# Reordering the routing, the attention input and the z projection of a hybrid layer stack, with the step sizes made inside the scan's block

## The chip, the cores and the metric

The kernel runs on one NeuronCore of a Trainium2 chip. The metric is device time of one execution in microseconds; lower is better. Before the change the median of three runs is 1391.19 us (1390.96 to 1392.72). A core has five engines with a queue of instructions each: TensorE (PE, matrix products and transposes), VectorE (DVE), ScalarE (ACT), GpSimd (POOL) and SyncE (SP, which only starts DMA transfers here). Each runs its own program in order; semaphores are all that binds them.

## The reference

Four parts in a row, each added to its input, on x of 4 sequences x 1024 tokens x 128 channels:

```python
x = x + mamba(layernorm(x))      # z, xBC, dt = split(u @ W_in.T); conv of 4 taps, silu
                                 # dt = softplus(dt + dt_bias); A = -exp(A_log)
                                 # h = h*exp(dt*A) + dt*x*B ; y = C.h + D*x   (a scan over 1024 tokens)
                                 # y*silu(z), RMS norm, @ W_out.T
x = x + ffn(layernorm(x))        # a shared expert, and the best 2 of 12 experts, weighted by a softmax over 2
x = x + attention(layernorm(x))  # 16 heads of 8, qkv = x @ attn_w.T + attn_b; masked softmax over keys; out_w
x = x + ffn(layernorm(x))        # the same ffn once more
```

What the change touches: `dt` and the decays `exp(dt*A)` that are summed from it; `z`; the layernorms; the choice of the two experts (`logits`, `top_k`) with the tables that send each token to a slot of its experts; and `q`, `k`, `v`.

## The kernel before

The 4096 tokens are 32 tiles of 128, a tile's tokens on the 128 partitions. A step is GROUP = 4 tiles; the routing goes in rounds of ROUND = 2 steps, four rounds in all. The program is a row of blocks. In a block each engine has its own function; a block starts on all engines when the one before is over on all. No scheduler orders anything: the order on an engine is the order in the code, and semaphore counts are written by hand.

The blocks, and the names in the profile's rows: mamba inputs and scan (`m_`), routing 1 (`f1r_`), experts 1 (`f1e_`), attention input (`aq_`), attention groups (`ag_`), routing 2 (`f2r_`), experts 2 (`f2e_`).

**Mamba inputs** (`mamba_inputs`). Per step DVE normalises four tiles into `h`, TensorE transposes them into `pT` (L279), ScalarE copies `pT` twice (`hTs` L248 for the next product, `hT` L249 for the scan), TensorE multiplies with the columns of z and dt into the one `pZ` of four banks (L285), ScalarE takes silu of z (L252) and copies dt (`dtx`, L253). After the eighth step comes the chain of step sizes: DVE L207 to L235, ScalarE L256 to L264, three products with triangular and full matrices on TensorE (L293). The softplus is written with Abs, Exp and Ln; ScalarE loads a table of coefficients when it goes from one function to another.

**Scan** (`mamba_scan`). Its prologue runs seven projections (L409) through `pX`; ScalarE copies (L492) and scales (L494) each; DVE does the three other taps of the convolution on six (L577); then decays (L428, L515) and the first score product on DVE (L587).

**Routing** (`ffn_route`, run twice, as f1 and f2). Round q: DVE adds the residual (L1013 or L1016) and takes mean and variance, ScalarE takes the standard deviation (L946), writes the normalised `h` (L955), TensorE transposes it (L863), ScalarE copies it to `hT` (L960), TensorE makes the logits (L871), DVE adds their bias (L1037). Only in f2 TensorE first transposes the attention's result (L847), ScalarE copies it (L941) and TensorE projects it (L855); DVE's residual adds that. After the rounds DVE chooses two experts for all 32 tiles (twelve ops, L1075 to L1083), TensorE counts how many earlier tokens chose each (L917, L919), DVE makes places from it, and then four portions of tables: `at_tile` (L1119), `at_place` (L1121) on DVE, `token_at` on POOL (L830) and ScalarE (L990), and a product of the two, the map (L931). From the map DVE makes rows and sources (`row_f`, L1126 to L1130), by which POOL gathers the tokens of the experts. The shared expert (`hidden`, L892, L900) is slipped in between: its part 0 stands between the logits and the counts on TensorE.

**Attention input** (`attn_qkv`). Per step DVE adds the experts' results (L1416), takes the moments, normalises (L1584); TensorE transposes (L1667), ScalarE copies (`hTs` L1647), TensorE makes q and k (`pQ`, L1672) and v (L1675). q and k are kept as a sum of three bf16 parts: ScalarE copies `pQ` to `full` (L1652) and to part 0 (L1653), DVE subtracts (`rest`, L1590), ScalarE casts to part 1 (L1643), DVE subtracts again (part 2, "lows", L1603), and SP stores the parts (`put_parts`, L1536); the block ends when the last ones have landed.

## Time and profile before

| | us |
|---|---|
| median of three runs | 1391.19 |
| profiled execution | 1390.23 |
| its span | 1388.5 |
| mamba inputs | 0 to 53.4 |
| scan, start to first score product | 53.9 to 78.6 |
| routing 1 | 239.4 to 322.2 |
| attention input | about 531 to 621 |
| attention groups | 621.5 to 1066.3 |
| routing 2 | 1066.9 to 1159.0 |
| TensorE busy | 1141.0 (82%) |
| DVE busy | 974.1 (70%) |
| ScalarE busy | 858.9 (62%) |
| POOL busy | 587.3 (42%) |

The time outside the span (1.7 us) is start and end of the program. Shares of the whole span mix stages with different limits; the touched stages have to be read one by one, by which engine waits for which. Times of rows are counted from the span's start.

### The profile page before, as it was taken

What the parts mean: (1) busy time and instruction counts of PE and PEld (TensorE: products, weight loads), DVE (VectorE), ACT (ScalarE), POOL (GpSimd) and SP (SyncE); (2) the same over time, 40 slices, a digit from 0 to 9 for tenths busy, and PEclk for the clock granted to TensorE, in tenths of its full rate; (3) what the DMA queues carried; (4) which work ended last, traced back from release to release, by engine and by line L of the source; (5) the groups of instructions that cost most, each with busy time, mean ns of one, the idle gap of its engine ahead of it and who ended that gap; (6) DMA issues with size and microseconds to landing.
All of it is one profiled execution on the core that took longest, in us unless ns stands there. A gap on an engine that the chain in (4) does not pass through costs nothing. (4 is left out here: it accounts for less than half of the span.)

```text
span 1388.5 us, 34386 instructions
## 1 busy us (share of the span) xinstructions
PE 1141.0 (82%) x9744; PEld 797.5 (57%) x9745; DVE 974.1 (70%) x2270; ACT 858.9 (62%) x2031; POOL 587.3 (42%) x662
## 2 busy tenths in 40 slices
PE   4599997677999994546998998979998686999991
PEld 3257775557999992322333333433333656999991
DVE  4477784785666666859896997969971375666666
ACT  4579885525666663431786886868887524666660
POOL 0057786225777771102221222212222225777771
PEclk9789999587999996665998998989999787999996
DMA  4000000250111113851112111211200160111116
GB/s 115 0 1 1 0 1 1 89 201 30 51 52 51 49 50 111 241 190 25 26 37 41 26 28 36 39 27 28 48 5 2 53 237 24 51 51 51 49 53 191
DMA packets 80996, 81.95 MB, mean 59 GB/s; under 512 B 15890, under 2 KB 65682, under 8 KB 80886
## 3 DMA queue, kind: packets, MB, share of 16 engines
q1 hardware_dynamic: 64790, 55.35, 14.3%
q0 software_dynamic: 10240, 21.52, 5.3%
q10 hardware_dynamic: 5856, 3.67, 0.9%
q8 instruction: 62, 1.02, 0.3%
q14 instruction: 48, 0.39, 0.1%
HBM read 51.20 MB, written 29.23 MB: 58 GB/s over the span
## 5 line engine op out<-in xcount | busy, mean ns | idle before, releaser
L2101 DVE TENSOR_REDUCE ag_cand<-ag_pM 128x8 f32<-128x1024 f32 (+2 forms) x288 | 339.2, 1221 | 49.4 <-PE ag_pM L1928 24.3
L2057 ACT ACTIVATE ag_Pt<-ag_pS 128x512 f32<-128x512 f32 x576 | 309.6, 600 | 92.7 <-PE ag_pS L1946 86.7
L1946 PE MATMUL ag_pS<-a_q,a_k 51*128 51x512 bf16 (+3 forms) x768 | 189.4, 339 | 9.7 <-issue 8.6
L1920 PE MATMUL ag_pM<-a_k,a_q 48*128 48x128 bf16 (+3 forms) x1152 | 175.2, 292 | 22.5 <-PEq L1479 10.6
L1986 PE MATMUL ag_pO<-ag_Pt,a_vg 128*32 128x256 f32 (+2 forms) x2304 | 184.6, 398 | 6.8 <-issue 6.4
L1875 POOL TENSOR_SCALAR_AFFINE_SELECT ag_Pt<-ag_Pt 128x512 f32<-128x512 f32 (+1 forms) x96 | 75.6, 789 | 240.8 <-ACT ag_Pt L2057 239.6
L708 POOL DMA_INDIRECT f_xg<-h_rows,f_source x152 | 147.8, 972 | 58.9 <-issue 43.6
L1946 PEld LDWEIGHTS ag_pS<-a_q,a_k 51*128 51x128 bf16 x768 | 56.7, 95 | 139.0 <-ACT ag_Pt L2057 111.6
L1986 PEld LDWEIGHTS ag_pO<-ag_Pt,a_vg 128*32 128x32 f32 x2304 | 49.2, 109 | 76.0 <-issue 51.7
L1920 PEld LDWEIGHTS ag_pM<-a_k,a_q 48*128 48x128 bf16 x1152 | 65.4, 98 | 45.9 <-DVE ag_cand L2101 29.1
L1374 DVE SCALAR_TENSOR_TENSOR f2e_act_r<-f2e_pA,f2e_w,f2e_gl 128x128 f32<-128x128 f32 x228 | 66.0, 345 | 35.3 <-ACT f2e_gl L1328 35.2
L1240 POOL DMA_INDIRECT results<-f2e_yb,f_row x76 | 76.0, 1000 | 30.6 <-issue 21.7
L1240 POOL DMA_INDIRECT results<-f1e_yb,f_row x76 | 75.5, 993 | 31.2 <-issue 21.9
L1374 DVE SCALAR_TENSOR_TENSOR f1e_act_r<-f1e_pA,f1e_w,f1e_gl 128x128 f32<-128x128 f32 x228 | 66.0, 345 | 32.0 <-ACT f1e_gl L1328 31.0
L645 POOL TENSOR_TENSOR m_ma<-all_le,m_a 128x512 f32<-128x512 f32 x32 | 33.4, 1046 | 85.5 <-SPq L301 53.1
L1289 PE MATMUL f2e_pY<-f_We,f2e_act_r 128*128 x456 | 65.2, 279 | 4.2 <-DVE f2e_yb L1383 2.6
L1289 PE MATMUL f1e_pY<-f_We,f1e_act_r 128*128 x456 | 65.2, 279 | 4.1 <-DVE f1e_yb L1383 2.5
L1328 ACT ACTIVATE f2e_gl<-f2e_pG,f2e_w 128x128 f32<-128x128 f32 x228 | 66.7, 362 | 1.6 <-PE f2e_pG L1262 1.5
L1328 ACT ACTIVATE f1e_gl<-f1e_pG,f1e_w 128x128 f32<-128x128 f32 x228 | 66.7, 362 | 1.6 <-PE f1e_pG L1262 1.5
L1262 PE MATMUL f1e_pG<-f1e_xT,f1e_w 128*128 128x128 f32 x456 | 64.3, 278 | 0.0
L1262 PE MATMUL f2e_pG<-f2e_xT,f2e_w 128*128 128x128 f32 x456 | 64.1, 277 | 0.0
L1262 PE MATMUL f1e_pA<-f1e_xT,f1e_w 128*128 128x128 f32 x456 | 64.0, 277 | 0.0
(348 smaller groups left out, 2584.5 us busy)
## 6 DMA issues: line engine op xcount, KB each, us to landing
f_W<-in_We SPq DMA_DIRECT2D x8, 1152.0 KB, 10.3
qk_parts<-aq_part SPq DMA_DIRECT2D x14, 384.0 KB, 3.2
a_q<-qk_parts SPq DMA_DIRECT2D x28, 192.0 KB, 3.6
a_k<-qk_parts SPq DMA_DIRECT2D x28, 192.0 KB, 4.2
f_We<-in_We SPq DMA_DIRECT2D x8, 576.0 KB, 11.4
all_big<-results SPq DMA_DIRECT2D x16, 256.0 KB, 3.2
f2e_back<-results SPq DMA_DIRECT2D x16, 256.0 KB, 5.5
qk_parts<-aq_part SPq DMA_DIRECT2D x14, 256.0 KB, 3.4
```

Of the source, the lines that this page charges most:

```text
L708: nc.gpsimd.indirect_dma_start(sh.xg[j % UNROLL][:], None, sh.h_dram, bass.IndirectOffsetOnAxis(ap=sh.source[:, j:j + 1], axis=0)).then_in ...
L1240: nc.gpsimd.indirect_dma_start(sh.results, bass.IndirectOffsetOnAxis(ap=sh.row[:, j:j + 1], axis=0), yb[j % 2][:], None).then_inc(y_out[j ...
L1262: t = nc.tensor.matmul(p[:, k, :], w1[u][:, m * P:(m + 1) * P], xT[s][:], start=True, stop=True)
L1289: t = nc.tensor.matmul(pY[:, 0:D], act_r[s][:, k, :], sh.We2[:, ds(e, 1), k, :].rearrange("p a d -> p (a d)"), start=(k == 0), stop=(k == ...
L1328: t = nc.scalar.activation(gl[s][:, k, :], pG[s][:, k, :], ACT.Gelu, bias=w[:, BE1 + k:BE1 + k + 1])
L1374: t = nc.vector.scalar_tensor_tensor(act_r[s][:, k, :], pA[s][:, k, :], w[:, BE1 + KR + k:BE1 + KR + k + 1], gl[s][:, k, :], ALU.add, ALU. ...
L1875: nc.gpsimd.affine_select(diag, diag, pattern, ALU.is_ge, zero, base=0, channel_multiplier=-1).then_inc(masked, 1)
L1920: t = nc.tensor.matmul(pM[p][:, r, at * P:(at + count) * P], q[s][rows, j, qt * P:(qt + 1) * P], k[s][rows, j, first * P:(first + count) * ...
L1946: return nc.tensor.matmul(out[:, at * P:at * P + n], k[s][lanes, j, kt * P:(kt + 1) * P], q[s][lanes, j, tiles.start * P:tiles.stop * P], ...
L1986: t = nc.tensor.matmul(pO[32 * h:32 * h + 32, cols[0] * P:cols[1] * P], vg[s][:, key, h, :], src[:, at * P:at * P + n], start=first, stop= ...
L2057: nc.scalar.activation(Pt[u % UNIT_SLOTS][:, r, :], pS[slot][:], ACT.Exp, scale=SCALE).then_inc(s_taken, 1)
L2101: nc.vector.tensor_reduce(out, src, AX, ALU.max).then_inc(m_taken, 1)
```

## The change

In short: (1) pZ becomes two halves with a silu and a dt copy each, and the `hTs` copy goes, TensorE reading `hT`; (2) the chain of step sizes moves to the prologue of the scan's block, spread among its projections, taps and copies; (3) the routing's rounds are reordered on ScalarE and TensorE, with the projection of f2 two rounds ahead; the choice and the counts are made for 24 tiles first and then for 8; the tables come in another order, and what doesn't need the map is done ahead of the wait for it; (4) in the attention input the normalising goes from DVE to ScalarE, `full` goes (two ops read `pQ` itself), `pQ` is doubled, v is one op in place of four; the last step's stores are issued by the next block, which also has the wait for them.

```diff
 def mamba_inputs
-                    for j in range(GROUP):
-                        t = nc.tensor.matmul(pZ[:, j, 0:D_INNER + SSM_HEADS], hTs[:, 1 - s, j * P:(j + 1) * P],
...
+                    for half in range(2):
+                        pe.wait_ge(dt_ready, max(2 * n - 3 + half, 0))
+                        for j in range(GROUP // 2):
+                            tile = (n - 1) * GROUP + half * (GROUP // 2) + j
+                            t = nc.tensor.matmul(pZ[half][:, j, 0:D_INNER + SSM_HEADS], hT[:, tile * P:(tile + 1) * P],
...
 def mamba_scan, tensor
-            for j in range(ITEMS_AHEAD):
+            for j in range(CONV_CHUNKS):
                 in_proj((j // NB, j % NB, j // NB % 2))
-            pe.wait_ge(far_ready, 1)
+            pe.wait_ge(sp_dve, 10)
+            for k, lhsT in enumerate((sh.le, sh.gt, sh.ones)):
+                nc.tensor.matmul(cumulated[k], lhsT[:], sh.a[:].rearrange("p t h -> p (t h)"),
...
+            for j in range(CONV_CHUNKS, ITEMS_AHEAD):
+                in_proj((j // NB, j % NB, j // NB % 2))
+            pe.wait_ge(far_ready, 2)
+            pe.wait_ge(cum_exp, 3)
             decays((0, 0, 0))
 def mamba_scan, scalar
+            pre_copy((0, 0, 0))
+            act.wait_ge(sp_dve, 1)
+            nc.scalar.activation(sp_e[:], dtx, ACT.Abs).then_inc(sp_act, 1)
...
+            nc.scalar.activation(sp_e[:], sp_e[:], ACT.Exp, scale=-1.0).then_inc(sp_act, 1)
+            nc.scalar.activation(sh.A_neg[:], sh.A_neg[:], ACT.Exp).then_inc(sp_act, 1)
+            pre_copy((0, 1, 0))
+            act.wait_ge(sp_dve, 2)
+            nc.scalar.activation(sp_l[:], sp_w[:], ACT.Ln).then_inc(sp_act, 1)
+            for m in range(2, CONV_CHUNKS):
+                pre_copy((0, m, 0))
+            silu(0, 0)
+            pre_copy((1, 0, 1))
...
 def ffn_route, tensor
-            for q in range(ROUNDS + 1):
-                if AFTER_ATTENTION and q < ROUNDS:
-                    comb_transpose(2 * q)
-                    comb_transpose(2 * q + 1)
-                    residual(2 * q)
-                    residual(2 * q + 1)
...
+            if AFTER_ATTENTION:
+                both(comb_transpose, 0)
+                both(residual, 0)
+                both(comb_transpose, 1)
+                both(residual, 1)
+                both(comb_transpose, 2)
+            for q in range(ROUNDS):
+                both(h_transpose, q)
+                both(logits, q)
+                if AFTER_ATTENTION and q + 2 < ROUNDS:
+                    both(residual, q + 2)
+                if AFTER_ATTENTION and q + 3 < ROUNDS:
+                    both(comb_transpose, q + 3)
...
+            pe.wait_ge(route, ROUTE_FIRST)
+            counts(0, FIRST_CHOSEN)
             shared(0)
-
             pe.wait_ge(route, ROUTE_TAKEN)
...
+            counts(FIRST_CHOSEN, TILES).then_inc(counts_psum, 1)
 def ffn_route, scalar
+            for q in range(ROUNDS):
+                deviations(q)
                 if q >= 1:
-                    h_copy(2 * q - 2)
-                    h_copy(2 * q - 1)
-                if q < ROUNDS:
-                    deviations(q)
-                    normalised(2 * q)
-                    normalised(2 * q + 1)
+                    both(h_copy, q - 1)
+                both(normalised, q)
+                if AFTER_ATTENTION and q + 2 < ROUNDS:
+                    both(comb_copy, q + 2)
+            both(h_copy, ROUNDS - 1)
 def ffn_route, vector
                 if q >= 1:
+                    if q == ROUNDS:
+                        choose(0, FIRST_CHOSEN)
                     biased_logits(2 * q - 2)
                     biased_logits(2 * q - 1)
+            choose(FIRST_CHOSEN, TILES)
...
+        TABLES = (("tile", 0), ("place", 0), ("tile", 1), ("tile", 2), ("place", 1), ("tile", 3), ("place", 2), ("place", 3))
...
 def attn_qkv, scalar
...
                 if known(n, 1, STEPS + 1):
-                    act.wait_ge(rest_ready, n)
+                    act.wait_ge(rest_ready, n * 2)
                     nc.scalar.copy(part[1 - s][:, :, 1, :], rest[1 - s][:]).then_inc(mid_ready, 1)
                 if known(n, 0, STEPS):
+                    act.wait_ge(rstd_done, n * 2 + 2)
+                    act.wait_ge(hT_psum, less(n, 1))
+                    for j in range(GROUP):
+                        nc.scalar.activation(h[:, s, j, :], x_new[s][:, j, :], ACT.Identity, scale=rstd[s][:, j:j + 1],
+                                             bias=shift[s][:, j:j + 1]).then_inc(h_ready, 1)
+                    nc.scalar.copy(X[:, ds(n * GROUP, GROUP), :], x_new[s][:]).then_inc(x_kept, 1)
...
-                        nc.scalar.activation(full[s][:, w, :], pQ[w][:], ACT.Identity, bias=bqk[:, w:w + 1]).then_inc(high_ready, 1)
-                        nc.scalar.activation(part[s][:, w, 0, :], pQ[w][:], ACT.Identity, bias=bqk[:, w:w + 1]).then_inc(high_ready, 1)
+                        nc.scalar.activation(part[s][:, w, 0, :], pQ[s][w][:], ACT.Identity, bias=bqk[:, w:w + 1]).then_inc(high_ready, 1)
 def attn_groups, sync
+            put_parts(sp, sh, BATCH - 1, 1)
             put_max(0, 0)
+            for s in range(2):
+                sp.wait_ge(sh.parts_out[s], BATCH * OUTS)
             groups(sp, body)
```

FIRST_CHOSEN is 24, the tiles of the first three rounds; `both(stage, q)` calls a stage for the two steps of round q. In the attention input's DVE program `rests` now has two ops, one for q and one for k, that add the bias to `pQ` and subtract part 0, and `normalise` is replaced by `scales` (reciprocal, and one small op for the shift).

Three places in the order of an engine. ScalarE in the rounds of routing 1 before (std is the deviation, h the normalised rows, f_hT<-pT the copy of transposed h):

```order
L946 ACTIVATE f1r_std<-f1r_var,all_eps 128x8
L955 ACTIVATE f1r_h<-all_X,f1r_shift,f1r_rstd 128x128 x8
L960 COPY f_hT<-f1r_pT 128x512 x2
L946 ACTIVATE f1r_std<-f1r_var,all_eps 128x8
L955 ACTIVATE f1r_h<-all_X,f1r_shift,f1r_rstd 128x128 x8
L960 COPY f_hT<-f1r_pT 128x512 x2
L946 ACTIVATE f1r_std<-f1r_var,all_eps 128x8
```

and now:

```order
L967 ACTIVATE f1r_std<-f1r_var,all_eps 128x8
L976 ACTIVATE f1r_h<-all_X,f1r_shift,f1r_rstd 128x128 x8
L967 ACTIVATE f1r_std<-f1r_var,all_eps 128x8
L981 COPY f_hT<-f1r_pT 128x512 x2
L976 ACTIVATE f1r_h<-all_X,f1r_shift,f1r_rstd 128x128 x8
L967 ACTIVATE f1r_std<-f1r_var,all_eps 128x8
L981 COPY f_hT<-f1r_pT 128x512 x2
```

The copy of round q's h stood ahead of the deviation of round q+1; now the deviation comes first.

TensorE in the rounds of routing 2 before (pH<-ident,big transposes the attention's result, pH<-Wo,cT projects it, pT transposes h, pY are the logits):

```order
L847 MATMUL f2r_pH<-all_ident,all_big 128x128 x8
L855 MATMUL f2r_pH<-all_Wo,f2r_cT 128x128 x8
L863 MATMUL f2r_pT<-all_ident,f2r_h 128x128 x8
L871 MATMUL f2r_pY<-all_Wr,f_hT 128x12 x8
L847 MATMUL f2r_pH<-all_ident,all_big 128x128 x8
L855 MATMUL f2r_pH<-all_Wo,f2r_cT 128x128 x8
L863 MATMUL f2r_pT<-all_ident,f2r_h 128x128 x8
L871 MATMUL f2r_pY<-all_Wr,f_hT 128x12 x8
```

and now:

```order
L859 MATMUL f2r_pH<-all_ident,all_big 128x128 x8
L867 MATMUL f2r_pH<-all_Wo,f2r_cT 128x128 x8
L859 MATMUL f2r_pH<-all_ident,all_big 128x128 x8
L867 MATMUL f2r_pH<-all_Wo,f2r_cT 128x128 x8
L859 MATMUL f2r_pH<-all_ident,all_big 128x128 x8
L875 MATMUL f2r_pT<-all_ident,f2r_h 128x128 x8
L883 MATMUL f2r_pY<-all_Wr,f_hT 128x12 x8
L867 MATMUL f2r_pH<-all_Wo,f2r_cT 128x128 x8
L859 MATMUL f2r_pH<-all_ident,all_big 128x128 x8
L875 MATMUL f2r_pT<-all_ident,f2r_h 128x128 x8
L883 MATMUL f2r_pY<-all_Wr,f_hT 128x12 x8
```

Two projections and three transposes stand ahead of the first h; in a round the logits now come ahead of the projection.

TensorE behind the rounds of routing 1 before (pH<-hT,Ws is the shared expert's part 0, taken are the counts):

```order
L871 MATMUL f1r_pY<-all_Wr,f_hT 128x12 x8
L892 MATMUL f1r_pH<-f_hT,all_Ws 128x512 x4
L917 MATMUL f1r_pT<-f1r_taken,all_le_bf 128x396
L919 MATMUL f1r_pT<-f1r_taken,all_ones_bf 128x384
L919 MATMUL f1r_pT<-f1r_taken,all_ones_bf 128x372
```

and now, at the end of the first counts:

```order
L934 MATMUL f1r_pT<-f1r_taken,all_ones_bf 128x120
L934 MATMUL f1r_pT<-f1r_taken,all_ones_bf 128x108
L906 MATMUL f1r_pH<-f_hT,all_Ws 128x512 x4
L931 MATMUL f1r_pT<-f1r_taken,all_le_bf 128x108
L934 MATMUL f1r_pT<-f1r_taken,all_ones_bf 128x96
L934 MATMUL f1r_pT<-f1r_taken,all_ones_bf 128x84
```

The shared expert's part 0 stood ahead of all counts; now it stands behind those of 24 tiles and ahead of the rest.

## Rows read from the trace of the kernel before

**Rows 1.** The page, clock granted to TensorE in 40 slices of 34.7 us
```profile
PEclk9789999587999996665998998989999787999996
```

**Rows 2.** Timeline of the mamba inputs (start, us, engine, line, op, [idle before <-releaser])
```profile
35.13 1.99 PE L285 MATMUL m_pZ<-m_W_inT,m_hTs 128*128 128x260 f32 x8 [0.93 <-ACT m_dtx L253]
...
36.96 0.60 PE L279 MATMUL m_pT<-all_ident,m_h 128*128 128x128 f32 x4
...
38.50 1.99 PE L285 MATMUL m_pZ<-m_W_inT,m_hTs 128*128 128x260 f32 x8 [0.94 <-ACT m_dtx L253]
```

**Rows 3.** Timeline, from the step sizes to the first score of the scan
```profile
45.01 0.29 DVE L207 TENSOR_TENSOR m_dtx<-m_dtx,m_dt_bias 128x128 f32<-128x128 f32 x1 [11.71 <-ACT m_dtx L253]
...
53.94 3.75 PE L409 MATMUL m_pX<-m_hT,m_W_inT 128*128 128x512 f32 x4 [1.45 <-PEq L118]
...
78.58 0.69 DVE L587 TENSOR_TENSOR m_M<-m_decay,m_pT 128x512 f32<-128x512 f32 x1 [1.51 <-ACT m_xB L509]
```

**Rows 4.** Timeline of the first routing, third round to the counts
```profile
262.08 3.18 ACT L955 ACTIVATE f1r_h<-all_X,f1r_shift,f1r_rstd 128x128 f32<-128x128 f32 x8 [0.47 <-DVE f1r_shift L1032]
...
266.29 3.43 PE L871 MATMUL f1r_pY<-all_Wr,f_hT 128*128 128x12 f32 x16
...
268.82 0.30 ACT L946 ACTIVATE f1r_std<-f1r_var,all_eps 128x8 f32<-128x8 f32 x1 [1.70 <-DVE f1r_var L110]
...
277.50 0.55 DVE L1075 TENSOR_REDUCE f1r_top<-f1r_L 128x32 f32<-128x384 f32 x1
...
277.57 5.85 PE L892 MATMUL f1r_pH<-f_hT,all_Ws 128*128 128x512 f32 x8 [0.35 <-issue]
...
284.80 2.93 PE L919 MATMUL f1r_pT<-f1r_taken,all_ones_bf 128*128 128x384 bf16 x32
```

**Rows 5.** Timeline of the first routing, tables and map
```profile
293.80 1.43 DVE L1119 TENSOR_TENSOR f1r_at_tile<-all_tile_no_bf,f1r_slot_at 128x1216 bf16<-128x1216 bf16 x1
...
308.03 3.13 POOL L830 TENSOR_TENSOR f1r_token_at<-f1r_at_tile,all_choice_no 128x1216 bf16<-128x1216 bf16 x1 [5.11 <-DVE f1r_at_tile L1119]
...
309.60 2.84 DVE L1119 TENSOR_TENSOR f1r_at_tile<-all_tile_no_bf,f1r_slot_at 128x1216 bf16<-128x1216 bf16 x1
...
318.01 0.24 DVE L1126 SCALAR_TENSOR_TENSOR f1r_row_f<-f1r_pT,all_spare 128x76 f32<-128x76 f32 x1 [4.44 <-PE f1r_pT L931]
```

**Rows 6.** Timeline of the attention input, one step, and its end
```profile
593.36 1.23 DVE L1590 TENSOR_TENSOR aq_rest<-aq_full,aq_part 128x1024 f32<-128x1024 f32 x1 [1.06 <-ACT aq_part L1653]
...
594.62 1.04 ACT L1643 CAST aq_part<-aq_rest 128x1024 bf16<-128x1024 f32 x1 [0.69 <-DVE aq_rest L1590]
...
595.88 1.07 PE L1667 MATMUL aq_pT<-all_ident,aq_h 128*128 128x128 f32 x4 [2.69 <-DVE aq_h L1584]
...
596.99 0.58 ACT L1647 COPY aq_hTs<-aq_pT 128x512 f32<-128x512 f32 x1 [1.32 <-PE aq_pT L1667]
...
597.62 3.78 PE L1672 MATMUL aq_pQ<-aq_hTs,all_Wqk 128*128 128x512 f32 x4 [0.68 <-ACT aq_hTs L1647]
...
602.74 1.23 DVE L1590 TENSOR_TENSOR aq_rest<-aq_full,aq_part 128x1024 f32<-128x1024 f32 x1 [0.93 <-ACT aq_part L1653]
...
613.75 1.22 DVE L1603 TENSOR_TENSOR aq_part<-aq_rest,aq_part 128x1024 bf16<-128x1024 f32 x1 [0.32 <-ACT aq_part L1643]
...
621.59 0.61 PE L1920 MATMUL ag_pM<-a_k,a_q 48*128 48x128 bf16 x8 [10.62 <-PEq L1479]
```

**Rows 7.** Timeline of the second routing, rounds
```profile
1074.62 0.30 ACT L946 ACTIVATE f2r_std<-f2r_var,all_eps 128x8 f32<-128x8 f32 x1 [3.94 <-DVE f2r_var L110]
...
1089.88 3.78 PE L855 MATMUL f2r_pH<-all_Wo,f2r_cT 128*128 128x128 f32 x16 [2.58 <-ACT f2r_cT L941]
...
1095.16 1.96 PE L871 MATMUL f2r_pY<-all_Wr,f_hT 128*128 128x12 f32 x16 [0.24 <-ACT f_hT L960]
...
1102.32 0.69 DVE L1013 TENSOR_TENSOR all_X<-all_X,f2r_pH 128x512 f32<-128x512 f32 x1 [4.96 <-PE f2r_pH L855]
...
1106.50 0.30 ACT L946 ACTIVATE f2r_std<-f2r_var,all_eps 128x8 f32<-128x8 f32 x1 [0.61 <-DVE f2r_var L110]
```

More of the change, by code:

```diff
@@ L630, in _ @@
                                         ALU.mult).then_inc(wn_ready, 1)
[L631 to L634 removed]
+            taps(4)
+            dve.wait_ge(cum_exp, 3)
+            nc.vector.tensor_tensor(w_state, w_state, dt, ALU.mult).then_inc(sp_dve, 1)
+            taps(5)
+            assert ITEMS_AHEAD - 1 == 6
             steps(dve, step)
@@ L1517, in attn_qkv @@
         v_ready = sem("v_ready")
-        parts_out = [sem(f"parts_out{s}") for s in range(2)]
         fill_ready = sem("fill_ready")
@@ L1587, in rests @@
             def rests(n, s):
-                dve.wait_ge(high_ready, n * 4 + 4)
+                dve.wait_ge(high_ready, n * 2 + 2)
                 dve.wait_ge(mid_ready, less(n, 1))
-                nc.vector.tensor_tensor(rest[s][:], full[s][:], part[s][:, :, 0, :], ALU.subtract).then_inc(rest_ready, 1)
+                for w in range(2):
+                    nc.vector.scalar_tensor_tensor(rest[s][:, w, :], pQ[s][w][:], bqk[:, w:w + 1], part[s][:, w, 0, :],
+                                                   ALU.add, ALU.subtract).then_inc(rest_ready, 1)
```

379 lines of the change are left out of this document (178 added, 201 removed).

## The prediction

> **What bounds the kernel now.** The page's slices come first: TensorE's granted clock, 5 tenths in the slice of routing 1, 5 to 6 around the attention input, 7 to 8 in routing 2, 9 nearly everywhere else [rows 1]. The kernel is a row of blocks that start only when the one before is over on all engines, so a gain in one block moves all later blocks, and nothing is won across a border. The attention groups and the two expert blocks, most of the span, are not touched. The touched places are the mamba inputs and the start of the scan, the two routings, and the projection of the attention input. I read the timeline of each, looking for the op whose end everybody waits for.
>
> - Mamba inputs: a step of four tiles takes 3.37 us (35.13 to 38.50), while TensorE works 1.99 + 0.60. The rest is a wait for ScalarE's copy of dtx out of the one pZ [rows 2]. Then a serial chain for the step sizes runs from 45.01 on, TensorE idle but for three short products, and the scan's block starts at 53.94; its first score product ends the prologue at 78.58 [rows 3].
> - Routing 1: DVE sets the pace of the rounds (7.5 us each). Its biased logits of round q-1 come right behind the deviation op of round q and find their logits done: the copy of h, the products (3.43 us at the low clock) lie in DVE's shadow [rows 4].
> - Routing 2 has the same rounds at 10.6 us each (1074.62 to 1106.50, three rounds), with DVE idle 5 us a round behind the projection of the attention result, which waits for ScalarE's copy [rows 7].
> - The end of both routings is a string: choose, counts, tables, map. Last comes the map, waiting for POOL's token table, then row_f on DVE, which stood 4.44 us [rows 5].
> - Attention input: a step takes 9.38 us (593.36 to 602.74) and DVE waits only 0.93 of it: it is DVE's own work that bounds [rows 6].
>
> **The change, part by part** (in us, against the profiled execution: 1390.23, span 1388.5 and 1.7 around it; the median of the runs, 1391.19, is 1.0 above, so that I add 1.0 at the end).
>
> 1. Mamba inputs. With pZ in two halves and two silus and copies, TensorE need not wait: a step becomes 1.99 + 0.60 + 0.05 = 2.65. ScalarE has less than before (one copy of pT of two is gone). Seven steps x 0.72 = 5.0; the last silu and copy cover half a group, about 1 more (estimate). **-6**, bounds -3 (half of the wait stays) and -7 (all of the 0.93, seven times, and the tail).
> 2. The step-size chain goes from between the blocks into the prologue of the scan: 53.94 - 45.01 = 8.9, less 0.5 for ending and starting a block, which stays: **-8.4**. There it is not free. The prologue takes 78.58 - 53.94 = 24.6; DVE gets some 11 small ops (0.29 each by the first of the chain, about 3.3), ScalarE five more functions, and the three cumulative products come ahead of three projections. What hides them is that the convolution's taps wait for ScalarE anyway; what does not hide is ScalarE, which is the busier one here. By hand along the new order the first score falls 27.0 after the block's start: **+2.4**. Bounds: -2 (the projections, 3.75 for four, run at the high clock since the gap before them is shorter) and +8.9 (the chain as serial as it was). Together with 1: **-12**.
> 3. Routing 1, rounds. On ScalarE the copies of h(q-1) now stand behind the deviations of q. Behind these wait the logits on TensorE, and for them DVE's biased logits, which hold the residuals of round q+1 on DVE's queue. The logits of q-1 now end at deviation + 0.3 + copy 0.6 + 3.43 = +4.4, DVE goes on at +4.7 instead of +1.1: 3.6 lost a round, in two rounds that come before the last deviation: it moves from 268.82 to 276.0. This cover (logits in DVE's shadow) is given up here.
> 4. Routing 1, choice. Choose over 24 tiles (12 ops; over 32 tiles they take 0.6 each with the wait, from 277.50 to the counts before 284.80) takes 5.8 and starts at 280.7, hiding the last round's copies and logits: to 286.5. The second choose, 8 tiles, 12 x 0.28 = 3.4 (estimate), lies beside TensorE. The counts of 24 tiles start at 286.5; those of 32 took 2.93, so 2.8 to 5.6 here, I take 4.4 (low clock at first). Only then shared(0), which lay beside choosing before (5.85 from 277.57), stands in the path: with the clock up after the counts I take two thirds of it, 3.9, bounds 2.9 and 5.85; then 0.6 for the last counts. They end at 295.5 against 287.7: **+8**, bounds +2 and +10.
> 5. Tables, both routings. From the first table (293.80) to row_f (318.01) 24.2. DVE's second tile table now comes before the shared op that waits for TensorE, so POOL's next token table starts earlier; past, expert and gate move into the wait for the map (row_f's 4.44). POOL's op takes 3.13 beside a place table; I read this as 1.1 of the place table and 2.05 of its own. DVE's and POOL's ops one after another, 4 x (1.4 + 1.1 + 2.05) = 18.2; behind them the last map, 2.4 (row_f's wait of 4.44 less POOL's 2.05), and 1.1 of hand-overs: 21.7. **-2.5** each, bounds 0 and -4.1 (POOL and DVE beside each other), and -0.5 at the start of the experts' block, whose gathers need the source alone.
>
> The tile table of portion 3, issued at 309.60, took 2.84 against 1.43; POOL's op beside it ended at 311.16 (308.03 + 3.13), and from there to the table's end at 312.44 it is 1.28, a table's plain time [rows 5]. The Trainium skill, "SBUF — State Buffer", section "Who interferes with whom", says why: DVE and GpSimd share one port pair under an exclusive lock, whoever starts first keeps it for the whole instruction. By that rule the four pairs stay serial and the reorder gives -2.5; without it, -4.1. The row agrees with it.
>
> 6. Attention input. DVE loses the normalising (1.11), has two rest ops of 0.7 (as its add of 128x512 out of PSUM, 0.69 [rows 7]) instead of one of 1.23, one small op more, values in one op: about 7.7 of work instead of 9.38 - 0.93 = 8.45. But ScalarE's order becomes mid(n-1), h(n), hTs(n), part(n), and rest(n) needs part(n): one closed ring. Round it: rests 1.4, mid 1.04, h on ScalarE 1.6 (eight took 3.18 in routing [rows 4]), transposes 1.07, hTs 0.58, products to the last part 4.5 (5.1 in the rows, with one copy `full` less in between), hand-overs 0.4: **10.6** against 9.4. Before, h came from DVE beside the mid copy. All products at the high clock would make it 8.5; then DVE's own work with its hand-overs is next, some 8.5 too. Seven rings x 1.2 = +8.4; since the longer rings also hold waits for loads that the shorter ones showed, I take **+6.5**, bounds -6 (7 x -0.9) and +13 (7 x 1.8, all at the low clock with ScalarE's copy of X in the ring). At the end the block no longer waits for its last stores: the first score of the next block comes at 621.59, while the last lows end at 614.97; 0.6 for the border, less 0.7 for the longer tail: **-5.3**. The six stores move to the head of the next block's SP program, ahead of the first store of maxima, which has to wait for a whole group's maxima anyway. Part 6: **+1**.
>
> 7. Routing 2, rounds. Two projections are done ahead, so DVE's wait for them goes, and the ring of part 3 comes in: deviation(q), h copy, logits (1.96 at the high clock, 3.43 at the low [rows 4, 7]), then the projection of round q+1 (2.9 to 3.8), adds and statistics 2.5. First round 5.0 (no projection to wait for, DVE's own 4.2 by 1102.32 to 1106.50 and its start), the next two 8.5 to 10.8 and 8.5 to 11.9 (transposes of h behind the projection). Last deviation 1074.62 + 22 to 27.7, I take 1098.7 against 1106.50. From there the choice: 4.7 (or 2.9) + 5.8 + 4.4 + 3.9 + 0.8 = 19.6 against 18.9 in both routings before. **-7**, bounds -12 and +1; tables and gathers -3: **-10**.
>
> Sum: -12 + 8 - 3 + 1 - 10 = -16. 1390.2 - 16 = 1374.2, with the 1.0: **1375**.
>
> **Rivals.**
> - A, the rings turn at the high clock. For: TensorE's logits take 1.96 in routing 2 already, and denser rounds leave it less idle. Against: routing 1 shows 3.43 in all its rounds. Then logits stall DVE 2.1, not 3.6, routing 1 costs +1 (with tables), attention goes at 8.5 a step (-6 - 5), routing 2 -15: -12 + 1 - 11 - 15 = -37; half of that step from the forecast, as clocks mix, -27: 1364.
>
> The Trainium skill, "Perfetto Trace Analysis", section "Optimizing Scalar/DVE Operations", says that offloading from a saturated DVE to Scalar may make sense. By it part 6 is a gain, -11 in place of +1, the sum 1363. DVE waits only 0.93 of 9.38 in a step, which speaks for it; no run here shows the ring.
>
> - B, slower: the low clock in every new wait. Place: the rings of routing 1, routing 2 and attention, where TensorE now stands in each turn. Price: routing 1 +10, routing 2 0, tables -1 each, attention 10.8 a step without making up the result load, +8; inputs -9 (cold projections in the prologue): +7, 1398. It decides when the attention's step passes 10.8 and shared(0) keeps 5.85 behind the counts. For: pQ took 3.78 in the rows. Against: its parts must all come to their bound.
> - C, it does less than it says: routing 2's rounds gain nothing (their projections stay late behind the logits, 0 - 3), the rest as forecast: -12 + 5 + 1 - 3 = -9, and with attention half way to its upper bound (+3): -6, 1385. For: 3, 4 and 6 all add waits to rounds that had none; against: DVE's 4.96 in each round of routing 2 is there to be won.
>
> **Numbers.** Forecast 0.6, A 0.2, C 0.12, B 0.08. The range takes in A's half way and C: 1363 to 1386; the forecast's own is 1367 to 1383. A change under 0.2% (2.8 us) can't be told from none: faster 0.87, same 0.06 (between C and B), slower 0.07.
>
> **What would show it.** Right: pZ products without waits for dtx, scan's block at 39.5; first score 27 later; in routing 1 DVE waiting 3 to 4 us for pY in each round, shared(0) behind the counts; row_f waiting under 2 us; attention steps of 10 to 11 with DVE idle behind part; routing 2's rounds at 5, then 9 to 10, without a wait for pH. Wrong: logits at 1.96 in routing 1, attention steps under 9, a scan prologue over 30, or the next block's first products waiting for its loads.

## The result and the profile after

The median after is 1360.24 us (1356.49 to 1361.48, four runs), beside 1391.08 for the kernel before on the same chip: ratio 0.9773, 95% interval 0.9757 to 0.9788. The forecast was 1375, its range 1363 to 1386: the time lies below the range, and the gain is almost twice the 16 us of the sum. The span went from 1388.5 to 1359.7, by 28.8.

Since the program is a row of blocks, the span falls apart without a rest. Each number is read from the first operation of a block in both timelines:

| block | before | after | difference | forecast |
|---|---|---|---|---|
| mamba inputs and scan, to the start of routing 1 | 239.4 | 223.5 | -15.9 | -12 |
| routing 1, to the first product of the experts | 84.0 | 88.5 | +4.5 | +5 |
| experts 1 | 208.0 | 208.0 | 0 | 0 |
| attention input | 90.1 | 90.0 | -0.1 | +1 |
| attention groups | 445.4 | 436.0 | **-9.4** | **0** |
| routing 2, to the first product of the experts | 93.0 | 83.3 | -9.7 | -10 |
| experts 2 | 228.6 | 230.4 | +1.8 | 0 |

The routings and the attention input came within 1.1 us of their sums. What failed is the row for which the sum had nothing: the attention groups, whose code the change left alone, are 9.4 us shorter. The second miss is the first row, 3.9.

The page of after, the clock granted to TensorE in 40 slices, now of 34.0 us [rows 1]:

```profile
PEclk9699997588999996665999998989999787999996
```

The slice of routing 1 stands at 5 and those around the attention input at 6 6 6 5, both as before. The clock is no better in the touched places.

The timeline of the mamba inputs and the start of the scan after [rows 2, 3] (start, us, engine, line, op, idle before):

```profile
29.62 0.60 PE L217 MATMUL m_pT<-all_ident,m_h 128*128 128x128 f32 x4
...
30.06 1.92 PE L225 MATMUL m_pZ<-m_W_inT,m_hT 128*128 128x260 f32 x8
...
37.12 0.67 PE L348 MATMUL m_pX<-m_hT,m_W_inT 128*128 128x512 f32 x1 [1.00 <-PEq L118]
...
62.52 0.69 DVE L548 TENSOR_TENSOR m_M<-m_decay,m_pT 128x512 f32<-128x512 f32 x1 [1.47 <-ACT m_xB L455]
```

A step takes 2.19 (transposes at 25.24, 27.43, 29.62, 31.82), without a wait for dtx; the scan's block starts at 37.12 against 53.94, and its first score comes 25.4 us behind that start, against 24.6 before. The chain of step sizes costs the prologue 0.8.

Routing 1 after [rows 4, 5]:

```profile
258.60 0.30 ACT L967 ACTIVATE f1r_std<-f1r_var,all_eps 128x8 f32<-128x8 f32 x1 [6.02 <-DVE f1r_var L110]
...
259.43 3.59 PE L883 MATMUL f1r_pY<-all_Wr,f_hT 128*128 128x12 f32 x16 [4.97 <-ACT f_hT L981]
...
261.35 0.21 DVE L1058 TENSOR_TENSOR f1r_L<-f1r_pY,all_br 128x48 f32<-128x48 f32 x1 [2.01 <-PE f1r_pY L883]
...
263.30 0.45 DVE L1074 TENSOR_REDUCE f1r_top<-f1r_L 128x24 f32<-128x288 f32 x1
...
270.04 4.54 PE L934 MATMUL f1r_pT<-f1r_taken,all_ones_bf 128*128 128x384 bf16 x24
...
274.42 3.66 PE L906 MATMUL f1r_pH<-f_hT,all_Ws 128*128 128x512 f32 x8
...
278.85 0.16 DVE L1119 TENSOR_SCALAR f1r_n_int<-f1r_pT 128x12 int32<-128x12 f32 x1
...
306.78 0.24 DVE L1170 SCALAR_TENSOR_TENSOR f1r_row_f<-f1r_pT,all_spare 128x76 f32<-128x76 f32 x1
```

This is parts 3 to 5 in kind: DVE stands 2.01 and then 1.50 for the logits in a round, a round takes 10.35 (248.25 to 258.60) against 7.5; 24 tiles are counted in 4.54 (4.4 in the sum), then shared(0) holds the last counts up by 3.5 (274.42 to 277.91; 3.9 in the sum). row_f comes with no wait.

The attention input after, one ring and the end [rows 6]:

```profile
585.46 1.41 DVE L1620 SCALAR_TENSOR_TENSOR aq_rest<-aq_pQ,all_bqk,a_part 128x512 f32<-128x512 f32 x2 [2.74 <-ACT a_part L1686]
...
587.85 1.64 ACT L1676 ACTIVATE aq_h<-aq_x_new,aq_shift,aq_rstd 128x128 f32<-128x128 f32 x4
...
589.55 1.12 PE L1695 MATMUL aq_pT<-all_ident,aq_h 128*128 128x128 f32 x4 [4.06 <-ACT aq_h L1676]
...
595.75 1.41 DVE L1620 SCALAR_TENSOR_TENSOR aq_rest<-aq_pQ,all_bqk,a_part 128x512 f32<-128x512 f32 x2 [2.48 <-ACT a_part L1686]
...
610.07 0.61 PE L1952 MATMUL ag_pM<-a_k,a_q 48*128 48x128 bf16 x8 [3.93 <-PEq L1529]
```

The ring of part 6 closes: in the ring shown DVE waits 2.5 to 2.7 behind part 0, ScalarE writes h only behind the middle cast, TensorE stands 4.06 for it. From the first rest to the last it is 74.0 us (+12.7 to +86.7 from the block's start), 10.6 a step; before it was 67.5, though one of its steps, of 12.7, held a wait of 4.18 for a load of the experts' results (579.69); the longest such wait in after is 1.76. The end gives that back: the next block starts 1.5 us after the last rest's lows began (608.53) instead of 7.8 after them.

Routing 2 after, rounds [rows 7]:

```profile
1058.10 0.30 ACT L967 ACTIVATE f2r_std<-f2r_var,all_eps 128x8 f32<-128x8 f32 x1 [0.73 <-DVE f2r_var L110]
...
1068.48 0.30 ACT L967 ACTIVATE f2r_std<-f2r_var,all_eps 128x8 f32<-128x8 f32 x1 [0.96 <-DVE f2r_var L110]
...
1072.29 0.69 DVE L1034 TENSOR_TENSOR all_X<-all_X,f2r_pH 128x512 f32<-128x512 f32 x1 [0.78 <-PE f2r_pH L867]
...
1076.25 0.30 ACT L967 ACTIVATE f2r_std<-f2r_var,all_eps 128x8 f32<-128x8 f32 x1 [3.44 <-DVE f2r_var L110]
```

With 1052.46 ahead of these the rounds take 5.6, 10.4 and 7.8, where before had 10.6 on average; DVE's wait for pH is 0.78 (1.69 a round earlier) where it was 4.96.

**Where the 9.4 us come from.** The attention groups are one loop on each engine, four turns of three groups. The waits of TensorE's products in that block "for issue" (the profile shows nothing that they wait for), as total us, number of times and longest; before:

```profile
PE ag_pS L1946 <- issue: 8.6, 3, 3.1
PE ag_pO L1986 <- issue: 6.4, 3, 2.4
```

and after:

```profile
PE ag_pS L1978 <- issue: 9.0, 3, 3.2
```

Three stops at the first score of a turn, in both: a loop of four turns jumps back three times. Three more stops a few operations later, in before alone. TensorE's timeline at one of the three jumps, before:

```profile
754.19 0.60 PE L1946 MATMUL ag_pS<-a_q,a_k 51*128 51x512 bf16 x1 [2.90 <-issue]
...
755.30 1.06 PE L1986 MATMUL ag_pO<-ag_Pt,a_vg 128*32 128x256 f32 x2
758.68 1.07 PE L1986 MATMUL ag_pO<-ag_Pt,a_vg 128*32 128x256 f32 x6 [2.32 <-issue]
```

and after:

```profile
742.61 0.60 PE L1978 MATMUL ag_pS<-a_q,a_k 51*128 51x512 bf16 x1 [2.88 <-issue]
...
743.74 1.08 PE L2018 MATMUL ag_pO<-ag_Pt,a_vg 128*32 128x256 f32 x8
```

The same eight products stand in one piece after, and are cut behind the second before. Stretches around the jump (us, busy time of PE, PEld, DVE, ACT, POOL, each with its number of instructions, then the granted clock, the DMA share and GB/s), before:

```profile
751.30:754.20 2.90, 0.01 (x1) 0.02 (x1) 0.72 (x1) 0.39 (x1) 1.09 (x2) 0.79 0.56 148
754.20:756.40 2.20, 2.16 (x6) 0.39 (x6) 1.14 (x1) 1.09 (x2) 0.00 (x0) 0.50 0.94 180
756.40:758.70 2.30, 0.01 (x3) 0.02 (x3) 0.09 (x1) 0.00 (x0) 0.00 (x0) 0.50 0.04 5
...
760.70:762.70 2.00, 2.00 (x15) 0.33 (x12) 1.23 (x1) 0.82 (x2) 0.64 (x1) 0.50 0.00 0
762.70:764.70 2.00, 2.00 (x30) 0.85 (x26) 1.20 (x2) 1.46 (x4) 0.00 (x0) 0.87 0.00 0
```

and after:

```profile
739.70:742.60 2.90, 0.03 (x4) 0.00 (x0) 0.76 (x1) 0.43 (x1) 1.14 (x2) 0.80 0.57 151
742.60:744.60 2.00, 1.99 (x12) 0.43 (x12) 0.92 (x1) 1.11 (x2) 0.00 (x0) 0.50 1.01 182
...
746.60:748.60 2.00, 2.00 (x22) 0.55 (x14) 0.94 (x2) 0.57 (x2) 0.63 (x1) 0.59 0.00 0
748.60:750.60 2.00, 2.00 (x31) 0.84 (x23) 2.00 (x2) 1.96 (x5) 0.06 (x1) 1.00 0.00 0
```

In a stop the other engines run dry too, and behind it the clock is at 0.50, that is 1.2 GHz of 2.4: for some 9 us before (754.2 to about 763.2), for some 5.6 after (742.6 to about 748.2; the slices at 0.87 and 0.59 are part low, part high). Over the whole block of before:

```profile
621.50:1066.90 445.40, 395.76 (x4624) 159.35 (x4625) 361.68 (x368) 324.86 (x625) 105.76 (x186) 0.92 0.14 29
```

In after the same products keep TensorE busy for 392.07. So the 9.4 are two things: 6.0 less idle for issue (15.0 to 9.0) and 3.7 less busy, since fewer products run at the low clock; together 9.7, of which other waits take 0.3 back.

The trace also holds the branch instructions at the end of TensorE's loops. The three that jump back in this loop, whose turn has 1973 instructions in the trace, take 3.28 to 3.71 us in before and 3.51 to 3.78 in after. All others that jump back, in loops of up to 520 instructions a turn, take 0.21 to 0.24. So the first stop is the jump itself.

A candidate for what TensorE waits for is seen among the transfers. The queue q8 of kind "instruction" moves one packet of 16 KB in each of the stretches 751.4 to 751.5 and 755.7 to 755.8 of before (packets, MB, share of 16 engines):

```profile
q8 instruction: 1, 0.02, 63.2%
...
q8 instruction: 1, 0.02, 95.8%
```

TensorE goes on 2.8 us after the one began to move (754.19) and 2.9 us after the other (758.68). In after there are the same two packets, at 739.7 and 743.5; behind the first it goes on after 2.8 us, behind the second it does not stop at all: it still had work. I read this so: TensorE's code comes in blocks, a jump back of this long loop has to fetch its target anew, and the block behind the target is asked for only then. Where the target lies near the end of its block, TensorE runs out of code a second time. In before it did, 2.2 us after it had gone on (754.19 to 756.36), and the change, which lengthens TensorE's program ahead of the loop, moved the loop off that place. This was the theory (the code's place). The experiments test the place and the jump; that the packets are the code waited for rests on their times and size.

The Trainium skill, "Runtime: NRT & Kernel Launch", section "Instruction fetch mechanics", states that instruction memory is refilled in blocks of 16 KiB (256 instructions) and that a taken branch to a target outside the window forces a fetch before execution goes on. The trace agrees: 47 packets of 0.77 MB in this block, 16 KB each, and 2.9 us at each jump. The same section has the crossing of a block's border mostly hidden; the trace agrees for straight code (below) and differs behind a jump, where a near border cost 2.3 us of stop.

### The profile page after: what moved, and what is told of

Same layout as the page of the kernel before. It is cut to its first block and busy times, and to the rows that moved or that the text cites. A ratio compares the mean times of both kernels' runs of the same rounds, so it can differ in the third digit from the quotient of the medians.

```text
span 1359.7 us, 34258 instructions
## 1 busy us (share of the span) xinstructions
PE 1132.5 (83%) x9746; PEld 793.5 (58%) x9747; DVE 973.6 (72%) x2254; ACT 856.7 (63%) x2054; POOL 587.5 (43%) x662
## 5 line engine op out<-in xcount | busy, mean ns | idle before, releaser
L1952 PE MATMUL ag_pM<-a_k,a_q 48*128 48x128 bf16 (+3 forms) x1152 | 174.9, 292 | 16.2 <-DVE ag_cand L2133 10.8
L2018 PE MATMUL ag_pO<-ag_Pt,a_vg 128*32 128x256 f32 (+2 forms) x2304 | 181.0, 397 | 0.4 <-POOL ag_Pt L1907 0.4
L1298 PE MATMUL f2e_pA<-f2e_xT,f2e_w 128*128 128x128 f32 x456 | 64.3, 278 | 0.0
## 6 DMA issues: line engine op xcount, KB each, us to landing
f_We<-in_We SPq DMA_DIRECT2D x8, 576.0 KB, 12.7
```

The lines of the kernel that those rows point to most:

```text
L1298: t = nc.tensor.matmul(p[:, k, :], w1[u][:, m * P:(m + 1) * P], xT[s][:], start=True, stop=True)
L1952: t = nc.tensor.matmul(pM[p][:, r, at * P:(at + count) * P], q[s][rows, j, qt * P:(qt + 1) * P], k[s][rows, j, first * P:(first + count) * ...
L2018: t = nc.tensor.matmul(pO[32 * h:32 * h + 32, cols[0] * P:cols[1] * P], vg[s][:, key, h, :], src[:, at * P:at * P + n], start=first, stop= ...
```

## The experiments

Kernels whose name begins with b start from before, with a from after. The kernel before, run beside them, had medians of 1392.46 (first four), 1391.53 (second four) and 1391.98 (last three), within 1.4 us of the 1391.08 above, so that times can be compared across the groups. Ratios are to the kernel before of the same group.

**b_pad24: before, its loop moved by 24 instructions.** TensorE's program of the attention input gets waits that are already met (two make one instruction).

```diff
 def attn_qkv, tensor
+            for _ in range(48):
+                pe.wait_ge(fill_ready, 1)
```

> The kernel before, with 24 more instructions in TensorE's program at the start of the attention input (waits that are met at once), nothing else. TensorE's loop over the attention groups so stands 24 instructions later in its program. Theory code place: in the kernel before, each of the three jumps back of that loop is followed by two stops of TensorE without a cause in the data (2.9 us at the loop's head, 2.3 us again 17 instructions later by a count of the program, 256 instructions being one block of code), and the second is a block border close behind the head. 24 instructions later the border lies ahead of the head, the second stop goes: attention groups from 445.3 to about 436, three times 3.1, the whole about 1382. Rival v layout: the shorter groups of the kernel after come from the new layout of v or from the moved stores; then this kernel stays at 445 in the groups and 1391 as a whole.

Measured: 1380.9, ratio 0.9916 (0.9887 to 0.9944). The attention groups take 431.9, and TensorE's second stop is gone, though not an instruction in that block differs from before. Its waits for issue there, and the block as a whole:

```profile
PE ag_pS L1948 <- issue: 8.8, 3, 3.1
624.70:1056.60 431.90, 388.46 (x4624) 158.00 (x4624) 361.53 (x368) 324.55 (x625) 105.71 (x185) 0.94 0.15 29
```

Packets of code in the block: 44, against before's 47. The gain of 13.5 is 4 more than the theory's 9.4: the stops are those of after, but the same products take 388.46 where after has 392.07, at a mean clock of 0.94 for 0.93. Why the clock was low for a shorter time behind the same stops is not shown.

**a_pad88: after, its loop moved by 88**, which by a count of the instructions of both programs puts it where it stood against the blocks in before.

```diff
 def attn_qkv, tensor
+            for _ in range(176):
+                pe.wait_ge(fill_ready, 1)
```

> The kernel after, with 88 more instructions in TensorE's program at the start of the attention input. By the same count the loop's head comes to stand as far ahead of a block border as in the kernel before (17 instructions). Theory code place: the second stop comes back in each of the three jumps, attention groups from 435.9 to about 445, the whole about 1369. Rival v layout or moved stores: groups stay at 436, the whole at 1360.

Measured: 1372.94, ratio 0.9858 (0.983 to 0.9887), the attention groups 445.0 as in before. TensorE's waits in them:

```profile
PE ag_pS L1980 <- issue: 8.6, 3, 3.0
PE ag_pO L2020 <- issue: 7.1, 3, 2.5
```

The second stop is back, in the kernel after. The attention input grew by 3.2 (the waits are not free), the groups by 9.0; the median lost 12.7. The two together show that the place of TensorE's code decides over the second stop: 24 instructions ahead of the loop take it away in before, 88 bring it back in after. One length was tried in each kernel; how near a border has to be was not measured.

**a_unroll and b_unroll: no jump at all.** TensorE's loop over the groups is written out, the other engines keep theirs.

```diff
 def attn_groups, tensor
-            groups(pe, body)
+            for g in range(GROUPS):
+                body(g, g % OPERANDS, 1 if g == 0 else (g - 1) // OPERANDS + 2)
```

> The kernel after, with the loop over attention groups written out on TensorE alone (16 bodies in a row, no jump back; the other engines keep their loop of three groups a turn). Theory of the code's place: TensorE's three stops of 2.9 us in that block, each with about 7 us at a low clock behind it, come from jumping back to code that has to be fetched anew; without a jump all three go, the block shrinks from 436 by 3 x (2.9 + about 1.5 of clock) = 13: 421 to 424, the time to 1345 to 1349. First rival (the stop belongs to the data: at these places TensorE waits for q and k or for the other engines' own jumps): the stops stay, the block stays at 435 to 437 and the time at 1360. Second rival (long straight code is fetched too slowly for TensorE): stops all along the block, over 440.

> The kernel before, with TensorE's loop over attention groups written out (nothing else). Theory of the code's place: before has six stops in that block (three behind the jumps, three more some 17 instructions further), after has three; written out, both have none, so that the block is 423 (as in after written out, 423.3) in place of 445: -22, 1368 to 1371 in all. The distance of the two written-out kernels is then the worth of the change by itself, free of the code's place: 1346.4 - 1369.5 = -23 with -19.4 from the sum of the other blocks. Rival (the attention groups of after are faster for another reason than stops, a changed order of loads or places in memory): the block stays 5 to 9 above the 423 of after written out, 1374 to 1378 in all.

Measured: a_unroll 1346.43, ratio 0.9675 (0.9659 to 0.9691), groups 423.3; b_unroll 1373.15, ratio 0.9863 (0.9847 to 0.988), groups 423.8. None of TensorE's products waits for issue in the block in either, and code moves in 37 packets in both. Of the three spells of low clock at the jumps two are gone; at the first a shorter one is left (744 to about 747 in a_unroll), where ScalarE, which keeps its loop, now shows a stop of its own: "ag_Pt <- issue", 2.5 us once in a_unroll, 4.9 in two in b_unroll, none in before and after. The block in a_unroll and in after, each from its first to its last operation:

```profile
609.10:1032.40 423.30, 386.44 (x4624) 157.66 (x4624) 359.85 (x368) 324.06 (x625) 105.76 (x185) 0.95 0.17 34
```

```profile
610.00:1046.00 436.00, 392.07 (x4625) 158.75 (x4625) 361.51 (x368) 324.71 (x625) 105.77 (x186) 0.93 0.16 33
```

The same products take TensorE 5.6 less (392.07 to 386.44), the mean clock goes from 0.93 to 0.95. A jump therefore costs (436.0 - 423.3) / 3 = 4.2 us net: 3.0 for the stop and 1.9 for the clock behind it, less 0.7 that ScalarE's stops and other waits take back. The near border cost (445.4 - 436.0) / 3 = 3.1 more, 3.0 by a_pad88 and 4.5 by b_pad24. The rivals in both expectations (the data, the order of loads) fall: with the code written out the stops for issue are gone and both kernels have the same block within 0.5. b_unroll came 2 above its expectation in the median; its scan began at 55.4 in place of 53.9, though nothing is changed ahead of it.

**b_zhalves: part 1 alone**, before with pZ in two halves and hT as operand (the edit of the diff above), the chain of step sizes left between the blocks. As in the change, the loops of the inputs are written out too; TensorE's jumps back there took 0.23 us each in before.

> The kernel before, with part 1 of the change alone: pZ in two halves, hT in place of hTs; the chain of step sizes stays between the blocks. By the trace of after (a step takes 2.19 in place of 3.37, as TensorE's last group of products runs under the next transposes): seven steps x 1.18 = 8.3, and 0.5 at the tail; the scan's block starts at 45 to 45.5 against 53.94. By the prediction's own size (2.65 a step and -6): at 48. Its code on TensorE is about 97 instructions longer ahead of the attention groups, so that by the theory of the code's place these lose their second stop, though nothing in them changes: 432 to 437 against 445. Together 1371 to 1374; if the code's place has no part in it: 1382 to 1383.

Measured: 1369.71, ratio 0.9832 (0.9816 to 0.9849). The scan's block starts at 45.2 against 53.9: part 1 is worth 8.8. And the attention groups take 435.6 in place of 445.4, without the second stop:

```profile
PE ag_pS L1946 <- issue: 8.5, 3, 3.1
```

A change of the mamba inputs saves 9.8 us some 560 us later, more than where it was made.

**a_dve_h: after, normalising of the attention input back on DVE.**

```diff
 def attn_qkv, vector
-                nc.vector.scalar_tensor_tensor(shift[s][:], mean[s][:], -1.0, rstd[s][:], ALU.mult, ALU.mult)
...
+                for j in range(GROUP):
+                    nc.vector.tensor_scalar(h[:, s, j, :], x_new[s][:, j, :], mean[s][:, j:j + 1],
+                                            rstd[s][:, j:j + 1], ALU.subtract, ALU.mult).then_inc(h_ready, 1)
 def attn_qkv, scalar
...
-                    for j in range(GROUP):
-                        nc.scalar.activation(h[:, s, j, :], x_new[s][:, j, :], ACT.Identity, ...
```

> The kernel after, with the normalising of the attention input back on DVE (four ops behind the reciprocal, as before) and ScalarE without it; two rest ops, doubled pQ, one op for v and the moved stores stay. Theory ring: the step of 10.55 is the ring rest, mid copy, h on ScalarE, transposes, copy, products, part; with h on DVE beside the mid copy 1.4 leave the ring, the step is 9.1 to 9.3 and the block 90.2 becomes about 80.5, the whole about 1350. Rival DVE bound: DVE's own work, now 1.1 longer a step, gives the step; then 10.0 or more and the block stays over 87.

Measured: 1352.36, ratio 0.9711 (0.9682 to 0.9739). One ring in its timeline:

```profile
578.40 1.41 DVE L1623 SCALAR_TENSOR_TENSOR aq_rest<-aq_pQ,all_bqk,a_part 128x512 f32<-128x512 f32 x2 [0.76 <-ACT a_part L1684]
...
579.93 1.11 DVE L1616 TENSOR_SCALAR aq_h<-aq_x_new,aq_mean,aq_rstd 128x128 f32<-128x128 f32 x4
...
581.10 0.76 PE L1693 MATMUL aq_pT<-all_ident,aq_h 128*128 128x128 f32 x4 [2.33 <-DVE aq_h L1616]
...
587.15 1.41 DVE L1623 SCALAR_TENSOR_TENSOR aq_rest<-aq_pQ,all_bqk,a_part 128x512 f32<-128x512 f32 x2 [0.31 <-ACT a_part L1684]
```

The transposes start 1.2 after h begins on DVE, beside ScalarE's middle cast; in after h begins 1.0 after that cast began (586.90, 587.85), when it is nearly over, and takes 1.64. A mean step is 9.5 ((78.7 - 12.0) / 7) against 10.6, the block 82.0 against 90.0. Six of the seven steps take 8.2 to 9.2; the other, 13.8, holds a wait of 5.20 for a load (565.02). So the ring was what set the step, and the rival (10.0 or more, over 87) falls.

**a_act_order: after, the copies of h ahead of the deviations** on ScalarE in both routings, as before had them.

```diff
 def ffn_route, scalar
-                deviations(q)
                 if q >= 1:
                     both(h_copy, q - 1)
+                deviations(q)
                 both(normalised, q)
```

> The kernel after, with one change of order on ScalarE in the rounds of both routings: the copies of h of round q-1 stand ahead of the deviations of round q again. Theory of the prediction (part 3): routing 1 loses DVE's 3.5 us wait for pY in two rounds, its last deviation comes 5.7 earlier after the block's start (35.1 to 29.4) and the counts end 4 to 6 earlier; routing 2 gains 0 to 2. The whole about 1355. Rival: the rounds are bound by DVE and POOL on the shared port, and the wait only moves: under 2 in routing 1.

Measured: 1348.38, ratio 0.9682 (0.9643 to 0.9721): routing 1 is 8.3 shorter than in after, routing 2 5.1, more than expected in both. (The attention groups are 2.5 shorter too, behind the same three stops, at a mean clock of 0.94 as in b_pad24.) Its timeline in routing 1:

```profile
252.62 0.30 ACT L967 ACTIVATE f1r_std<-f1r_var,all_eps 128x8 f32<-128x8 f32 x1 [1.70 <-DVE f1r_var L110]
...
253.80 0.45 DVE L1074 TENSOR_REDUCE f1r_top<-f1r_L 128x24 f32<-128x288 f32 x1
...
261.71 4.96 PE L934 MATMUL f1r_pT<-f1r_taken,all_ones_bf 128*128 128x384 bf16 x24
...
270.94 0.16 DVE L1119 TENSOR_SCALAR f1r_n_int<-f1r_pT 128x12 int32<-128x12 f32 x1
```

The round is at 7.5 again (245.11 to 252.62), so the last deviation comes 5.7 earlier. Beyond that the first choice starts 1.2 after that deviation and not 4.7 (263.30 - 258.60): the logits of the third round are done by then. From deviation to places it is 18.3 in place of 20.2. In routing 2 the last deviation comes 2.2 earlier and the places come 3.5 sooner after it. So the change gives away in ScalarE's order what the choice in two pieces could win.

**a_shared_late: after, shared(0) behind the counts of all tiles.**

```diff
 def ffn_route, tensor
             counts(0, FIRST_CHOSEN)
-            shared(0)
             pe.wait_ge(route, ROUTE_TAKEN)
             counts(FIRST_CHOSEN, TILES).then_inc(counts_psum, 1)
+            shared(0)
 def ffn_route, vector
-            shared(0)
...
             dve.wait_ge(route, last)
...
+            shared(0)
```

> The kernel after, with one thing moved in both routings: the shared expert's part 0 stands behind the counts of all 32 tiles on TensorE (and its product with the gate on DVE just ahead of the tables), instead of between the counts of 24 tiles and those of 8. My theory (part 4 of the prediction: shared(0) lies in the path to the places, some 3.9 us of it): the places come 3 to 4 us earlier in each routing, of which 1 to 1.5 us is given back where DVE now meets shared(0) at the tables; -2 to -3 us a routing, 1354 to 1357 in all. Rival (the second choice of DVE sets the last counts, shared(0) lies in its shadow): the places come at most 1 us earlier, and what DVE gives back makes it 0 to +3: 1360 to 1363.

Measured: 1357.93, ratio 0.9767 (0.9751 to 0.9783): not to be told from after by the medians. The traces show both halves of the theory, the second larger than expected: the places come 4.2 and 4.9 earlier (routing 1 at +51.2 for +55.4 from the block's start), and behind them 2.5 and 3.4 are given back, where I expected 1 to 1.5: the experts start 1.7 and 1.5 earlier.

**best1 to best3: what the runs point to.** best1 is after with the last three edits, best2 is best1 with the loop written out, best3 is best2 without the third.

> The kernel after with three edits at once: normalising of the attention input back on DVE, the copies of h ahead of the deviations on ScalarE in both routings, and the shared expert's part 0 behind all counts. They lie in different places, so by my theory their gains add: 1360.2 - 7.9 (measured alone) - 11.9 (measured alone) - 4 to 0 (the third) = 1336 to 1341. Rival (the gain of the second contained what the third would give, since earlier counts leave shared(0) in the shadow, and the code's place in the attention groups moves): 1341 to 1350.

> The kernel best1 with TensorE's loop over attention groups written out as well. Theory of the code's place: 13 us below best1, 1323 to 1328. Rival (the stops belong to the data): as best1, 1336 to 1341.

> The kernel after with normalising back on DVE, the copies of h ahead of the deviations on ScalarE, and TensorE's loop over attention groups written out; the shared expert's part 0 stays where after has it, between the counts. From the kernel with all four: routing 1 reached its experts at +82.1 there and +80.2 here, the second at 77.9 to 81.8 and 78.2: 1327 to 1330, 0 to 4 below 1331.5. If that fourth edit did help in company: 1333 to 1336.

Measured: best1 1345.39, ratio 0.9669 (0.9653 to 0.9685); best2 1331.45, ratio 0.9574 (0.9558 to 0.959); best3 1330.04, ratio 0.9554 (0.9531 to 0.9577). best1 fell to its rival: with the copies in the better order the late shared(0) brings the places forward again (+43.5 for +47.8) but row_f comes at +76.8 where a_act_order has +74.9; the gains do not add. The written-out loop does add, 13.9 from best1 to best2; best2's 1323 to 1328 was missed because best1 was 1345. best3 is 61.9 us below the kernel before and 30 below the one after. Between best2 and best3 the runs do not decide (1328.9 to 1333.9 and 1326.1 to 1332.5).

## Why the prediction was wrong, step by step

- **The step that failed is a term put at nothing: "The attention groups and the two expert blocks, most of the span, are not touched", with nothing in the sum for them.** The code of the groups was not touched, its place was. That gave 9.4 of the 12.8 us by which the sum of -16 missed the -28.8 of the spans. The rows were there to be seen: TensorE's list of waits has "ag_pO <- issue" in before, 6.4 us in a block that is the longest of all; the prediction weighed only the waits of the touched places. That the length of the program ahead would take them away could not be read from a row of before.
- **Part 1 (-6) was mis-sized:** 8.8, by b_zhalves. I added the transposes' 0.60 to the products' 1.99; in after the transposes begin 0.44 ahead of the products (29.62, 30.06) and a step is 2.19, not 2.65. The bound of -7 took away the whole wait of 0.93 and nothing else, so it was too tight as well.
- **Part 2 (-8.4 + 2.4):** the block's start falls by another 8.1 (45.2 to 37.1), and the prologue pays 0.8 in place of 2.4. Right in kind, 1.3 too cautious.
- **Parts 3 and 4 (+8):** +7.0 to the places (the ops behind the last counts). The mechanism was as told: logits at the low clock (3.59), DVE standing for them, shared(0) in the path. A round lost 2.85, not 3.6, and a_act_order shows that the same wait also holds the first choice up.
- **Part 5 (-2.5 each, and -0.5):** -2.3 and -2.1 from the places to row_f, nearer to the -2.5 of a serial DVE and POOL than to the bound of -4.1; -0.1 and 0.0 at the gathers.
- **Part 6 (+1):** -0.1. The ring is 10.6 as summed and costs 6.5 as taken, the load's wait included; the end gave 6.8 and not 5.3. a_dve_h shows the ring to be the cause.
- **Part 7 (-10):** -9.7. The rounds took 5.6, 10.4 and 7.8 for "5.0, then 8.5 to 10.8, 8.5 to 11.9"; the last deviation came 9.3 earlier for 7.8, the choice cost 1.8 more for 0.7. That the sum came so near is in part luck: the two misses take each other back.

Of the rivals, A gave 1364 and the sum with part 6 as a gain 1363, nearer to the time than the forecast, by mechanisms that did not happen: the logits of routing 1 ran at the low clock, and attention's step was 10.6 and not 8.5. The rule behind the 1363, offloading from a saturated DVE (the Trainium skill, "Perfetto Trace Analysis", section "Optimizing Scalar/DVE Operations"), is weighed by a_dve_h: taking the normalising off DVE cost 8.0 us here, though DVE waited only 0.93 of a step before [rows 6], since it put ScalarE's op into the ring. B fell: the blocks that it named as losing, routing 1 and the attention's steps, did lose, but 4.5 and 6.5, and the stores moved to the next block made up for the second. C fell: routing 2's rounds gained.

What stays open: blocks whose code is the same differ by 1 to 3 us between kernels. The scan starts at 53.9 in before, 55.0 in b_pad24 and 55.4 in b_unroll; the scan's block is 185.3 to 186.7 long, experts 2 228.2 to 230.5. The +1.8 of experts 2 in after is of that size and its cause was not tried. So the worth of the change free of the code's place is 19.4 us by the sum of the other blocks, and 25.7 by the spans of a_unroll and b_unroll (1345.0 and 1370.7); I can't say where between them it lies.

## What to carry to other kernels

A block that a change doesn't touch can still move: compare all blocks of both traces by their starts before explaining the difference by the edits. Look in TensorE's waits for stops "for issue" at a loop's head and a few operations behind it; where a long loop has few turns, try writing it out: here that took 13 to 22 us off the block and 14 to 19 off the whole, at the price of a longer program and one or two stops of ScalarE. An op taken off the busiest engine must not land in the ring that sets the step: add up the ring first.

## What the hardware showed that I had not expected

- A jump back of TensorE's loop of 1973 instructions stops it for 2.7 to 3.2 us, though no wait is shown, and the clock behind the jump shown stays at 1.2 GHz for some 5.6 us: 4.2 us a jump, net. Loops of up to 520 instructions jump back in 0.21 to 0.24 us.
- A packet on the queue of code began to move 2.8 to 2.9 us before TensorE went on, at both kinds of stop (751.4 to 754.19, 755.8 to 758.68).
- 24 instructions that do nothing, ahead of a loop, made the kernel before 11.6 us faster; 88 made the one after 12.7 us slower.
- Straight code of the same block (37 packets in 423 us, one in 11.4) never stopped TensorE for issue.
